# Maxima pieces of both heads in pairs, statistics and splittings at the end of a step

**Profiler page.** The page is one execution under the profiler, slowest core; times in us unless marked ns, Lnnn a source line. Parts: engine busy times, 40 slices in busy tenths (PEclk is TensorE's granted clock), DMA queues, the critical chain, the costliest instruction groups (busy, mean ns, idle before and its releaser), DMA issues.

```text
span 845.3 us, 12844 instructions
## 1 busy us (share of the span) xinstructions
PE 824.5 (98%) x4746; PEld 501.2 (59%) x4746; DVE 606.5 (72%) x1170; ACT 439.4 (52%) x595; POOL 570.8 (68%) x364
## 2 busy tenths in 40 slices
PE   8999999999999999999999999999999999999994
PEld 4655555545565555556545556554678798885441
DVE  4899968889769788778798777675776844335553
ACT  3246566656646666555666554666373323423333
POOL 0365499999997999997999997999101063323444
PEclk9999999999999999999999999999999999999998
DMA  9113400100000200001210000105099011584420
GB/s 304 51 50 111 141 1 26 52 2 26 26 1 27 93 9 26 26 1 28 70 32 26 27 1 27 51 26 201 15 305 334 0 61 41 177 271 132 123 72 25
DMA packets 61309, 63.77 MB, mean 75 GB/s; under 512 B 4024, under 2 KB 51904, under 8 KB 61248
## 3 DMA queue, kind: packets, MB, share of 16 engines
q1 hardware_dynamic: 55008, 54.81, 20.5%
q0 software_dynamic: 2688, 6.31, 2.1%
q10 hardware_dynamic: 3552, 1.84, 0.8%
HBM read 44.83 MB, written 19.16 MB: 76 GB/s over the span
## 4 chain that ended last, share of the span: by engine, by line
PE 84%; DVE 12%; ACT 1%; issue 1%; DMA 1%; POOLq 0%; POOL 0%; ACTq 0%
PE st L951 21%; PE av L988 20%; PE mx L936 6%; PE bg L1600 5%; PE bu L1600 5%; PE bt L1609 4%; PE bgu L1921 3%; PE misc L1005 2%; PE misc L910 2%; PE bank_a L429 2%; PE bank_a L402 2%; PE bgu L1918 1%; PE br L1609 1%; PE by L1921 1%; DVE xT L358 1%; PE mx L1021 1%
## 5 line engine op out<-in xcount | busy, mean ns | idle before, releaser
L685 POOL TENSOR_TENSOR accG<-accG,probs 128x1024 f32<-128x1024 f32 (+1 forms) x170 | 414.1, 2436 | 25.5 <-ACT probs L707 7.0
L707 ACT ACTIVATE probs<-st 128x1024 f32<-128x1024 f32 (+1 forms) x208 | 213.0, 1027 | 123.8 <-PE st L951 118.9
L787 DVE TENSOR_REDUCE mxp<-mx 128x1 f32<-128x512 f32 x285 | 185.7, 684 | 7.7 <-PE mx L936 6.8
L988 PE MATMUL av<-probs,V 128*64 128x512 f32 (+1 forms) x832 | 189.1, 597 | 0.9 <-ACT probs L707 0.9
L936 PE MATMUL mx<-K_hi,Q_hi 64*128 64x512 f32 (+1 forms) x405 | 131.8, 368 | 2.0 <-DVE mxp L784 1.5
L988 PEld LDWEIGHTS av<-probs,V 128*64 128x64 f32 (+1 forms) x832 | 57.8, 136 | 110.8 <-issue 93.1
L951 PE MATMUL st<-Q_hi,K_hi 64*128 64x512 f32 (+1 forms) x416 | 118.8, 453 | 1.4 <-ACT probs L707 1.4
L951 PE MATMUL st<-Q_lo,K_hi 64*128 64x512 f32 (+1 forms) x416 | 112.7, 398 | 0.0
L951 PE MATMUL st<-Q_hi,K_lo 64*128 64x512 f32 (+1 forms) x416 | 109.3, 392 | 0.0
L936 PEld LDWEIGHTS mx<-K_hi,Q_hi 64*128 64x128 f32 x405 | 66.4, 184 | 31.1 <-issue 12.2
L951 PE MATMUL st<-M,ones_r 64*128 64x512 f32 (+1 forms) x288 | 80.9, 395 | 0.0
(11 more groups left out here) (293 smaller groups left out, 1492.7 us busy)
## 6 DMA issues: line engine op xcount, KB each, us to landing
seed<-scratch_maxima SPq DMA_DIRECT2D x16, 512.0 KB, 3.8
w_gate_up<-in_gate_up SPq DMA_DIRECT2D x4, 2048.0 KB, 11.7
w_down<-in_down SPq DMA_DIRECT2D x2, 2048.0 KB, 9.4
scratch_sorted_x<-zero SPq DMA_DIRECT2D x6, 514.0 KB, 7.5
xs<-scratch_sorted_x SPq DMA_DIRECT2D x24, 128.5 KB, 2.5
scratch_base<-zero SPq DMA_DIRECT2D x6, 512.0 KB, 10.1
base<-scratch_base SPq DMA_DIRECT2D x24, 128.0 KB, 2.1
xring<-in_x SPq DMA_DIRECT2D x4, 512.0 KB, 8.5
```

The costliest lines, as they stand in the source:

```text
L685: pool.tensor_tensor(total[0:r], so_far[0:r], probs[0:r, place(S, t)], ALU.add).then_inc(g_add, 1)
L707: act.activation(probs[0:r, place(S, t)], st[g % 2][0:r, :], ACT.Exp, scale=DH ** -0.5).then_inc(a_probs, 1)
L787: dve.tensor_reduce(mxp[:, F % 2, h * QT + i, j:j + 1], bank[:, 0:kn], AX.X, ALU.max).then_inc(v_mx, 1)
L988: mm = pe.matmul(av[h * DH:(h + 1) * DH, :], V[0:r, t, (2 * p + h) * DH:(2 * p + h + 1) * DH], probs[0:r, place(S, t), h * QC:(h + 1) * QC ...
```

**Starting point.**

| | before |
|---|---|
| median of 3 runs | 847.1 us (846.94 to 847.75) |
| the profiled execution | 847.15 us, span 845.3 us |
| TensorE busy | 824.5 us (98%) |
| VectorE busy | 606.5 us (72%) |
| GpSimd busy | 570.8 us (68%) |
| ScalarE busy | 439.4 us (52%) |
| chain that ended last | TensorE 84%, VectorE 12%, ScalarE 1% |
| score products (line 951), share of that chain | 21% |
| values (line 988), share of that chain | 20% |
| pieces (line 936), share of that chain | 6% |

**Reference program.**

```python
q = (x @ Wq).reshape(b, n, HEADS, DIM_HEAD).transpose(0, 2, 1, 3)
k = (context @ Wk).reshape(b, m, HEADS, DIM_HEAD).transpose(0, 2, 1, 3)
v = (context @ Wv).reshape(b, m, HEADS, DIM_HEAD).transpose(0, 2, 1, 3)
scores = jnp.einsum('bhnd,bhmd->bhnm', q, k) * scale
attn = jax.nn.softmax(scores, axis=-1)
out = jnp.einsum('bhnm,bhmd->bhnd', attn, v)
out = out.transpose(0, 2, 1, 3).reshape(b, n, HIDDEN)
return out @ Wo + bo
...
x = _layernorm(x + _L0_xattn_ref(x, ctx_1024, ...), axis=-1)
```

**Change tried.** In runs of a step both heads now give their pieces at the same slots: after every tile of run 0, and at four places each of runs 1 and 2; the order of banks in runs 1 and 2 begins with `mx1`. The low part of the query rows (`split_low`) is taken after the last maxima of a step and no longer after piece 18; the low part of the output weights goes in two halves, at the end of steps 1 and 3; the layer norm's statistics go in two halves, after piece 18 and at the end of step p = 1, and no longer at its start. What follows from them moves one step on: the inverse and the norm to p = 2, the store of the normed rows and the load of the next rows to p = 3. `PIECE_SLOTS` counts slots from 0 in each run.

```diff
-PIECE_SLOTS = (((3, 7, 11, 16, 24), (5, 9, 16, 19, 24)),
-               ((0, 7, 9, 15), (2, 4, 12, 17)),
-               ((3, 5, 11, 17), (4, 7, 12, 14)))
+PIECE_SLOTS = (((4, 9, 14, 19, 24), (4, 9, 14, 19, 24)),
+               ((0, 7, 12, 17), (0, 7, 12, 17)),
+               ((3, 7, 12, 17), (3, 7, 12, 17)))
 PIECE_BANKS = (("mx0", "mx1", "av", "mx0", "mx1", "av", "mx0", "mx1", "av", "mx0"),
-               ("mx0", "mx1", "mx0", "mx1", "mx0", "mx1", "mx0", "mx1"),
-               ("mx0", "mx1", "misc", "mx0", "mx1", "misc", "mx0", "mx1"))
+               ("mx1", "mx0", "mx1", "mx0", "mx1", "mx0", "mx1", "mx0"),
+               ("mx1", "mx0", "misc", "mx1", "mx0", "misc", "mx1", "mx0"))
...
-WEIGHTS_PIECE, OUTPUT_WEIGHTS_STEP = 10, 1
+WEIGHTS_PIECE = 10
...
-HIGH_ORDER = (("wq", 0), ("x", 0)) + (("wo", 0),) + tuple(
-    part for S in range(1, STEPS) for part in (("x", S), ("o", S - 1))
-    if (S in SPLIT_STEPS if part[0] == "x" else S - 1 in SPLIT_OUTPUTS))
...
+WEIGHT_HALVES = {1: 0, 3: 1}
+
+
+def split_order(parts, last):
+
+    order = [("wq", 0), ("x", 0)] + last
+    for S in range(1, STEPS):
+        for part in parts:
+            if part == "wo" and S in WEIGHT_HALVES:
+                order.append((part, WEIGHT_HALVES[S]))
+            if part == "o" and S - 1 in SPLIT_OUTPUTS:
+                order.append((part, S - 1))
+            if part == "x" and S in SPLIT_STEPS:
+                order.append((part, S))
+    return tuple(order)
+
+
+HIGH_ORDER = split_order(("o", "x"), [("wo", 0)])
+LOW_ORDER = split_order(("o", "x", "wo"), [])
...
-                if p == 1 and c > 0:
+                if p == 3 and c > 0:
                     sp.wait_ge(a_x2, c * QT)
                     sp.dma_start(x2_tiles[:, (c - 1) * QT:c * QT, :], x1[:]).then_inc(d_x2, 16)
...
-                    if p == 1 and n == 0 and c > 0:
+                    if p == 2 and n == 0 and c > 0:
                         inverse(c - 1)
...
-                    if t == SPLIT_AFTER and S in SPLIT_STEPS:
-                        split_high(S)
                     for later in SEEDS_AFTER.get(t, ()):
                         place_seed(S, later)
                     if t == SPLIT_AFTER and S - 1 in SPLIT_OUTPUTS:
                         output_high(S - 1)
-                    if p == 1 and t == NORM_AFTER and c > 0:
+                    if t == SPLIT_AFTER and S in SPLIT_STEPS:
+                        split_high(S)
+                    if p == 2 and t == NORM_AFTER and c > 0:
                         norm(c - 1)
...
+            def weights_low(half):
+                rows = slice(half * PAIRS // 2, (half + 1) * PAIRS // 2)
+                dve.wait_ge(a_split, HIGH_ORDER.index(("wo", 0)) + 1)
+                dve.tensor_tensor(wo_lo[:, rows], wo[:, rows], wo_hi[:, rows].bitcast(F32), ALU.subtract).then_inc(v_split, 1)
...
-            def statistics(c):
-                for i in range(QT):
+            def statistics(c, tiles):
+                for i in tiles:
                     dve.wait_ge(v_r, c * QT + i + 1)
                     dve.bn_stats(st6[:, i], x1[:, i]).then_inc(v_link3, 1)
...
                 max_rows(S)
-                if p == 1 and c > 0:
-                    statistics(c - 1)
...
-                        if n == SPLIT_PIECE and S in SPLIT_STEPS:
-                            split_low(S)
                         if n == SPLIT_PIECE and S - 1 in SPLIT_OUTPUTS:
                             output_low(S - 1)
+                        if n == SPLIT_PIECE and p == 1 and c > 0:
+                            statistics(c - 1, range(0, QT // 2))
...
                     all_maxima(S + 1)
-                    if S == OUTPUT_WEIGHTS_STEP:
-                        dve.wait_ge(a_split, HIGH_ORDER.index(("wo", 0)) + 1)
-                        dve.tensor_tensor(wo_lo[:], wo[:], wo_hi[:].bitcast(F32), ALU.subtract).then_inc(v_split, 1)
+                    if S in SPLIT_STEPS:
+                        split_low(S)
+                    if S in WEIGHT_HALVES:
+                        weights_low(WEIGHT_HALVES[S])
+                    if p == 1 and c > 0:
+                        statistics(c - 1, range(QT // 2, QT))
```

More of the change, by code:

```diff
@@ L507 @@
 SPLIT_AFTER, SPLIT_PIECE = 8, 18
-WEIGHTS_PIECE, OUTPUT_WEIGHTS_STEP = 10, 1
+WEIGHTS_PIECE = 10
 SPLIT_OUTPUTS = tuple(range(STEPS - PAIRS))
-HIGH_ORDER = (("wq", 0), ("x", 0)) + (("wo", 0),) + tuple(
-    part for S in range(1, STEPS) for part in (("x", S), ("o", S - 1))
-    if (S in SPLIT_STEPS if part[0] == "x" else S - 1 in SPLIT_OUTPUTS))
-LOW_ORDER = HIGH_ORDER[:2] + tuple(
-    part for S in range(1, STEPS) for part in (("x", S), ("o", S - 1), ("wo", 0))
-    if (S in SPLIT_STEPS if part[0] == "x" else S - 1 in SPLIT_OUTPUTS if part[0] == "o" else S == OUTPUT_WEIGHTS_STEP))
+WEIGHT_HALVES = {1: 0, 3: 1}
[12 more added lines that the diff above has]
+LOW_ORDER = split_order(("o", "x", "wo"), [])
 RING = 8
@@ L823, in output_low @@
                                   ).then_inc(v_split, 1)
-            def statistics(c):
-                for i in range(QT):
+            def statistics(c, tiles):
+                for i in tiles:
                     dve.wait_ge(v_r, c * QT + i + 1)
                     dve.bn_stats(st6[:, i], x1[:, i]).then_inc(v_link3, 1)
-                links[0] += QT
-                for i in range(QT):
-                    dve.wait_ge(v_link3, links[0] - QT + i + 1)
+                links[0] += len(tiles)
+                for n, i in enumerate(tiles):
+                    dve.wait_ge(v_link3, links[0] - len(tiles) + n + 1)
                     dve.bn_aggr(mv3[:, i], st6[:, i]).then_inc(v_mv3, 1)
```

**Estimate beforehand.** The prediction took the tensor engine as busiest in the attention, losing time between products. Pairs at about +1 us, splits -1.5, store and reload -1.5 and statistics +0.5 were summed to about -1.5 us: 845.6 us, 8 in 10 between 840.5 and 850.

**Effect.** Change in run time: +0.17%.

| | before | after |
|---|---|---|
| median | 847.42 us (20 runs) | 848.80 us (20 runs) |
| span of the profiled execution | 845.3 us | 847.2 us |
| ratio after / before | | 1.0017, 95% interval 1.0010 to 1.0024 |

The change made the kernel slower by 0.17%, 1.4 us. The sign of the forecast (-1.5 us) was wrong; its range holds the time.

What follows compares the result with a forecast made beforehand.

Steps and rivals of the forecast that it cites:

- run 1, waits for banks: Run 1, two banks: a pair needs both reductions of the pair before, so second pieces wait; about +0.4 us a step.
- run 0, fewer waits for exponentials: Run 0: six slots between a tile and the one reusing its place remove most waits; about -0.4 us a step.
- run 2: Run 2: eight short products stand together with no scores beside them, against fewer waits for exponentials; +0.1 us a step.
- statistics: Layer norm statistics: hidden at present, they partly move between pieces; +0.5 us.
- splits: The 1.48 us split leaves the busy middle of three steps for the idle time at their end; -1.5 us.
- store and reload: Residual rows' store and reload no longer hold up the next step's seed (4.1 us of waits, partly on the path); -1.5 us.
- the sum of the pairs: Paired pieces in runs 0, 1 and 2 taken together over fifteen steps: about +1 us.
- The moves: Moved work: splits -1.5 us, store and reload -1.5 us, statistics +0.5 us.
- The strongest way to the other side: The pieces' second bank also stalls in runs 0 and 2, 0.3 us more a step; time about 850 us.

Runs made afterwards that it cites:

- the moves alone: Kernel before plus the moved statistics, splittings, inverse, norm, store and reload, with the slots and banks of before in all three runs: 844.08 us, ratio 0.9963.
- one split put back: Changed kernel with step 0's split after piece 18 again, the other splits at the end of their steps: 846.96 us, ratio 0.9996 to before.

**Why the prediction was wrong.**

In short: a step has three runs of score products, and between them stand the pieces, rough scores from which VectorE takes a row maximum; a piece is written to a bank, and the bank is free for the next piece when that maximum has been taken. Steps are counted from 0.

Main cause of the measured outcome: run 1 of a step gives its pieces in pairs with two banks only. The second piece of a pair has to wait until the reduction of the second piece of the pair before has emptied its bank. Before, pieces came one by one, and while VectorE reduced one bank the next piece filled the other, so six reductions ran without a gap in 4.01 us; in pairs, VectorE stands idle 0.34 and 0.36 us between the couples, six take 4.56 us, and run 1 takes 5.57 instead of 5.01 us in each of 15 steps: +8.4 us. With run 1's pieces put back one at a time and all else as changed, the kernel took 840.25 us instead of 848.80 us. With the pairs kept and only the reductions of run 1 cut to half their columns, run 1 fell to 5.05 us and the kernel to 839.73 us.

The forecast added the terms below. Its pairs come to +0.1 us a step, 1.5 us in fifteen steps, where it wrote "about +1 us"; added up exactly it is -1.0 us and not -1.5 us. The measured side is read from the traces of the two kernels.

| term | forecast, us | traces, us |
|---|---|---|
| run 1, waits for banks | +6.0 | +8.4 |
| run 0, fewer waits for exponentials | -6.0 | -5.3 |
| run 2 | +1.5 | +0.6 |
| statistics | +0.5 | -1.65 |
| splits | -1.5 | -2.6, and +2.2 before the projection |
| store and reload | -1.5 | 0 |

What turned the sign is the sum of the pairs: forecast at about +1 us, measured +4.7 us (8.55 us lost by the pairs of run 1, 3.8 us won by those of runs 0 and 2). The moves were forecast at -2.5 us and gave -3.0 us alone, but that is luck: none of their three terms was right. Errors to both sides also kept the time within the stated range.

- **Run 1, forecast at +0.4 us a step for exactly this wait.** The mechanism was right, the size too small: +0.56 us, 2.4 us more over 15 steps, which is more than the whole forecast change. What was sized too small is the time for which a bank is taken. The forecast set the two reductions of a pair (about 1.34 us) against the five slots to the next pair (1.16 us). But a reduction can begin only when its product is done: in step 7 the third pair starts at 332.53 us, its first reduction at 332.96 us, 0.43 us later, and its second ends at 334.25 us. That is 1.72 us for a pair, and the next pair comes after 1.18 us. So the last piece starts 5.13 to 5.16 us after the run's start, and 4.62 to 4.65 us before. Nearly the whole loss lies there: the other two waits of a run (0.19 and 0.16 us) cost next to nothing, since the third tile starts about 2.34 us after the run's start in either kernel, held by the exponential of the first.
- **Run 0, forecast at -0.4 us a step.** Right in kind, too large: with one pair between two tiles the run takes 6.22 instead of 6.50 us, -0.29 us, and the sums and values after it 0.08 us less. The wait of score products for exponentials fell from 23.3 to 7.8 us over the attention. The pairs of runs 0 and 2 together are worth 3.8 us (844.08 us with the moves alone, 840.25 us with these pairs as well).
- **Run 2, forecast at +0.1 us a step.** It stayed at 4.74 us in plain steps; in the three steps with p = 0 that give pieces and projections of the output it grew by 0.21 us.
- **The statistics, called hidden at present, +0.5 us.** This step failed: they weren't hidden. Run 0 of steps 5, 9 and 13, where they stood at the start, took 7.05 us beside 6.50 us in other steps before, and 6.50 to 6.53 us with the moves alone. Counted from VectorE's mask product to the first reduction they look hidden (2.76 us with the statistics, 2.62 us without), but in these steps that product itself comes late, after two residuals. Counted from TensorE's transposition at the start of the step, it is 386.71 - 383.08 = 3.63 us against 319.06 - 316.07 = 2.99 us. The rows of VectorE before, an ordinary step (7), then step 9 (L772 is the mask product, L787 the reductions, L810 the residuals, L828 the statistics):

```profile
316.44 0.69 DVE L772 TENSOR_TENSOR M<-mx,mask 128x512 fp32r<-128x512 f32 x1 [2.62 <-PE mx L891]
318.46 0.69 DVE L777 TENSOR_TENSOR Q_lo<-misc,Q_hi 128x512 fp32r<-128x512 f32 x1 [1.33 <-ACT Q_hi L691]
319.06 1.28 DVE L787 TENSOR_REDUCE mxp<-mx 128x1 f32<-128x512 f32 x2
...
383.28 0.76 DVE L810 TENSOR_TENSOR x<-mx,x 128x256 f32<-128x256 f32 x2 [4.49 <-PE mx L1021]
383.95 0.68 DVE L772 TENSOR_TENSOR M<-mx,mask 128x512 fp32r<-128x512 f32 x1
384.55 1.39 DVE L828 BATCH_NORM_STATS2 st<-x 128x6 f32<-128x256 f32 x4
...
386.71 1.28 DVE L787 TENSOR_REDUCE mxp<-mx 128x1 f32<-128x512 f32 x2
```

- **The splits, forecast at -1.5 us.** Run 2 of steps 2, 6 and 10 became shorter by 2.6 us. What was not seen: a split at the end of a step stands in front of the next projection. In steps 1 and 3 the projection waited 1.2 and 1.0 us for it, +2.2 us. That wait isn't a property of the place alone: with the moves alone it was 0.09 us in both, because the splits began 0.39 and 0.76 us before the end of an addition of GpSimd and took 1.48 and 1.84 us; in the changed kernel they began 0.1 and 0.36 us after an addition's start and took 3.34 and 3.09 us.
- **The store and reload moved off the seed's way, forecast at -1.5 us.** This step failed, since that wait isn't on the path that sets the time: the wait of ScalarE for seeds did fall from 4.1 to 0.4 us, and no stretch of TensorE became shorter by it. Run 1, which begins with the seeded tiles, took 5.01 to 5.03 us in the steps with that wait (6, 10, 14) as in the others.
- **The strongest way to the other side, that the second bank also stalls runs 0 and 2 by 0.3 us a step,** didn't happen: run 0 became shorter, and run 2 grew in three steps only.

In sum, the moves alone gave 3.0 us (844.08 us against 847.1), the pairs of runs 0 and 2 gave 3.8 us, and the pairs of run 1 took 8.55 us. A third bank for run 1 wasn't tried, since the values and the sums use the other two banks there; that the reductions of pairs in two banks make the loss is shown by the shorter reductions and by the single pieces, but the number of banks wasn't changed by itself.

**What to carry to other kernels.**

In this kernel, giving two products together that need two buffers worked where three banks turn (run 0: gain) and lost where two did (run 1): there producer and consumer took turns (VectorE idle 0.34 and 0.36 us between couples), while single products overlapped. Runs 0 and 1 differ in more than their banks, so the number of banks is the likely reason and not a shown one. Decide it for each stretch, not once for the kernel: set the whole time for which a buffer is taken, from the start of the product that fills it to the end of the read that empties it (1.72 us for a pair here), against the time to its next use (1.18 us), and not the reads alone. To judge whether work is hidden, count from the event that the bottleneck engine sets, not from an instruction of the same busy engine, which may itself be late.

**What the runs showed of the hardware that was not expected.**

The same subtraction of 128x1024 elements from SBUF to SBUF on VectorE showed durations from 1.22 to 3.34 us, set by how much of an addition of GpSimd (2.36 us) was still to run when it began: it ended 1.08 to 1.09 us after the addition's end in 23 of 24 cases, and took 1.22 us in the one that began before an addition. The waiting stands in the profile as busy time, not as a wait. Moving it by some tenths of a microsecond decides whether the next projection waits a microsecond. That fits with one split put back having removed the waits of two steps (1.8 us instead of the expected 1.2).
